# A graph layer: table of normed node features in the chip's memory, gathered through four slots

## Chip, core and metric

The kernel runs on one core of one Trainium2 chip. The metric is the device time of one execution in microseconds (us). TensorE is called PE here, VectorE DVE, ScalarE ACT, GpSimd POOL, and SyncE, which issues most transfers, SP.

## What is computed

A graph layer over 12,500 nodes of 64 features and 200,000 edges of 64 attributes, in float32. Edges come sorted by `dst`.

```python
h = jnp.maximum(_layernorm(x, axis=-1), 0.0)
# in the layer, with x = h, row, col = src, dst:
msg = jnp.concatenate([x[row], edge_attr], axis=1)
msg = _mlp(msg, w1_0, b1_0, w1_1, b1_1, w1_2, b1_2, g1, be1, w1_o, b1_o)
agg = jax.ops.segment_sum(msg, col, num_segments=x.shape[0])
h = jnp.concatenate([x, agg, u[batch]], axis=1)
return x + _mlp(h, w2_0, ..., w2_o, b2_o)
# and outside: x = x + that
```

`_mlp` is three products with bias and relu, a layer norm over the 64 features, and an output product with bias.

## The kernel before

**Stages.** A short preparation (constants, indices turned into tables `src_tab` and `dst_tab`, folded weights), then a loop over 196 groups of 1,024 edges, then a stage over 13 pairs of node blocks, which runs the second `_mlp` and writes the result.

**A group.** POOL issues eight indirect transfers (line 376), each of which fetches 128 rows of the raw `x` from the chip's memory, by the indices in `idx`, into one of two slots of `raw`. The last group has four. DVE takes the statistics of the gathered rows (618) and of the third layer's output of the group before (628), builds the one-hot matrix that assigns 128 edges to a window of 64 nodes (635), runs a chain of small steps for both statistics together (642 to 684, with the square root on ACT, 244), subtracts the mean from the raw rows (655, which frees the slot through `s_free`) and applies relu and scale (688). So the layer norm of a node's features is computed anew for each of its edges. PE then turns these rows (864) and the edge attributes (849), multiplies three layers (874 and 876, 897, 859), turns the third (870) and sums the centred outputs into node windows with the one-hot matrix (885). ACT applies bias and relu (443, 457, 474), copies the turned rows (447, 464) and centres and scales (`cen`, 452). DVE adds the four windows into `node_in` (610).

**Order.** It is written out by hand, one program for each engine, bound by counting semaphores. Three groups are in work at once: in iteration i, PE opens group i, ends the third layer of i-1 and sums i-2. A gather into a slot waits for the indices (`s_ix`, waited for with a constant) and for `s_free` of the slot. DVE writes the indices for the group after next in the middle of its iteration (649).

**The nodes' part in the loop.** In 52 of the iterations DVE also norms two tiles of 128 nodes (622, 659, 692) and adds the normed to the raw features in `xn` (696).

**After the loop.** POOL adds the output bias `bo_all` to all of `xn`, in 13 instructions (410), and later adds `xn` to each scaled result (415). DVE meanwhile goes on with the last groups.

## Time and profile before

| | us |
|---|---|
| median of three runs (2187.95 to 2189.77) | 2188.02 |
| span of the profiled execution, first to last instruction | 2170.2 |
| first gather starts | 5.48 |
| last gather starts | 2036.88 |
| first node matmul starts | 2081.12 |
| POOL busy | 1569.5 (72%) |
| PE busy | 1633.8 (75%) |
| DVE busy | 1315.9 (61%) |
| ACT busy | 1184.9 (55%) |

The profile is of one execution; 17.8 us of the median lie around its span. An engine's rows in order of time give start, duration, and in brackets the idle time before it and what the profile thinks ended it. That releaser is inferred from semaphore events that fall near the end of the wait, so it can be an event that the engine did not wait for. A busy share is a mean over stages with different limits, and idle time of an engine that is not the limit costs nothing.

### The profile page before, as it was taken

How to read it: one execution, taken by the hardware profiler on the slowest of the kernel's cores; microseconds unless marked ns; L12 is line 12 of the kernel's file. 1: busy time of each engine (PE TensorE's matmuls, PEld its weight loads, DVE VectorE, ACT ScalarE, POOL GpSimd, SP SyncE). 2: the span in 40 equal slices, each digit the busy share in tenths (PEclk: the TensorE clock that was granted, in tenths of full speed). 3: DMA queues.
4: the chain of work that ended last, by engine and by line, in shares of the span. 5: the costliest groups of instructions: out<-in, count | busy, mean ns of one | idle time of the engine just before them, and what ended most of it. 6: DMA issues, size and time to landing. Idle time of an engine off the chain costs nothing.

```text
span 2170.2 us, 34525 instructions
## 1 busy us (share of the span) xinstructions
PE 1633.8 (75%) x7556; PEld 910.8 (42%) x7556; DVE 1315.9 (61%) x7403; ACT 1184.9 (55%) x2873; POOL 1569.5 (72%) x1607
## 2 busy tenths in 40 slices
PE   5777877767777778677776787787777877777587
PEld 3344444434443344344443444444434444443244
DVE  6666666666656555565565555655655556556745
ACT  4556666556565555555555555555555555555443
POOL 7777777777777777777777777777777777777702
PEclk8988888898889888988889888888888888889789
DMA  5211111121112221222222212222222122222001
GB/s 146 55 49 49 50 48 52 48 52 50 49 50 52 52 50 50 52 52 50 50 50 54 50 50 50 54 50 49 50 54 50 50 51 53 50 50 54 22 17 43
DMA packets 163365, 111.39 MB, mean 51 GB/s; under 512 B 30384, under 2 KB 138196, under 8 KB 163348
## 3 DMA queue, kind: packets, MB, share of 16 engines
q0 software_dynamic: 50048, 51.35, 11.2%
q1 hardware_dynamic: 113156, 59.23, 9.4%
q10 hardware_dynamic: 144, 0.63, 0.1%
q8 instruction: 6, 0.10, 0.0%
q14 instruction: 11, 0.09, 0.0%
HBM read 107.89 MB, written 3.20 MB: 51 GB/s over the span
## 4 chain that ended last, share of the span: by engine, by line
POOL 29%; DVE 29%; DMA 19%; issue 17%; PE 4%; ACT 1%; POOLq 0%; SPq 0%; DVEq 0%; ACTq 0%
POOL raw L376 29%; DMA raw<-in_x_dram,idx 18%; DVE bn L628 8%; DVE bn L618 8%; DVE rows L655 5%; DVE st L642 1%; DVE idx L649 1%; DVE st L240 1%; DVE st L643 1%; DVE onehot L635 1%; PE l L955 1%; PE l L962 1%; DVE st L646 1%; PE l L967 1%; PE tb L978 1%
## 5 line engine op out<-in xcount | busy, mean ns | idle before, releaser
L376 POOL DMA_INDIRECT raw<-in_x_dram,idx x1564 | 1534.7, 981 | 499.9 <-issue 446.6
L618 DVE BATCH_NORM_STATS2 bn<-raw 128x6 f32<-128x64 f32 x1564 | 217.3, 212 | 759.1 <-DMA raw<-in_x_dram,idx 758.2
L859 PE MATMUL l<-h,w 128*128 128x512 f32 x392 | 296.4, 847 | 452.7 <-ACT h L474 451.8
L244 ACT ACTIVATE st<-st,eps 128x18 f32<-128x18 f32 (+2 forms) x211 | 65.1, 308 | 496.1 <-DVE st L240 493.3
L859 PEld LDWEIGHTS l<-h,w 128*128 128x128 f32 x392 | 68.7, 220 | 613.9 <-ACT h L474 612.2
L443 ACT ACTIVATE h<-l,w 128x512 f32<-128x512 f32 x196 | 134.5, 686 | 314.0 <-PE l L859 314.0
L874 PE MATMUL l<-xT,w 128*128 128x512 f32 x392 | 271.5, 782 | 0.0
L885 PE MATMUL agg<-onehot,cen 128*64 128x64 f32 x3128 | 224.5, 225 | 23.5 <-ACT cen L452 22.1
L452 ACT ACTIVATE cen<-t2b,shift,rstd 128x63 f32<-128x63 f32 x780 | 239.8, 422 | 2.7 <-DVE shift L684 2.7
L452 ACT ACTIVATE cen<-t2a,shift,rstd 128x63 f32<-128x63 f32 x784 | 241.1, 422 | 0.0
L885 PEld LDWEIGHTS agg<-onehot,cen 128*64 128x64 f32 x3128 | 197.4, 138 | 61.7 <-ACT cen L452 44.1
L897 PE MATMUL l<-h,w 128*128 128x512 f32 x392 | 220.2, 643 | 0.4 <-ACT h L457 0.3
L864 PEld LDWEIGHTS ta<-ident,rows 128*128 128x128 f32 x782 | 130.9, 189 | 205.8 <-DVE rows L688 179.8
L876 PE MATMUL l<-xT,w 128*128 128x512 f32 x392 | 211.9, 622 | 0.0
L864 PE MATMUL ta<-ident,rows 128*128 128x128 f32 x782 | 180.7, 375 | 22.5 <-DVE rows L688 22.4
L610 DVE TENSOR_TENSOR node_in<-node_in,agg 64x64 f32 x782 | 155.7, 199 | 23.4 <-PE agg L885 2.6
L457 ACT ACTIVATE h<-l,w 128x512 f32<-128x512 f32 x196 | 138.6, 707 | 53.6 <-PE l L876 53.0
L876 PEld LDWEIGHTS l<-xT,w 128*128 128x128 f32 x392 | 91.6, 234 | 135.8 <-issue 124.9
L849 PEld LDWEIGHTS tb<-ident,rows 128*128 128x128 f32 x782 | 98.6, 142 | 108.8 <-issue 107.9
L447 ACT ACTIVATE xT<-ta 128x512 f32<-128x512 f32 x196 | 116.7, 595 | 46.9 <-PE ta L864 46.8
L474 ACT ACTIVATE h<-l,w 128x512 f32<-128x512 f32 x196 | 133.1, 679 | 4.5 <-PE l L897 3.1
L688 DVE SCALAR_TENSOR_TENSOR rows<-rows,rstd 128x512 f32<-128x512 f32 x196 | 133.9, 683 | 0.2
(145 smaller groups left out, 2054.8 us busy)
## 6 DMA issues: line engine op xcount, KB each, us to landing
rows<-in_edge_attr_dram SPq DMA_DIRECT2D x195, 256.0 KB, 2.9
raw<-in_x_dram,idx POOLq DMA_INDIRECT x1564
xn<-in_x_dram SPq DMA_DIRECT2D x6, 512.0 KB
out_dram<-res SPq DMA_DIRECT2D x12, 256.0 KB, 2.1
nat<-in_src_dram SPq DMA_DIRECT2D x1, 768.0 KB
nat<-in_dst_dram SPq DMA_DIRECT2D x1, 768.0 KB
w<-in_weights_dram ACTq DMA_DIRECT2D x1, 614.0 KB, 4.2
rows<-in_edge_attr_dram SPq DMA_DIRECT2D x1, 64.0 KB
```

The lines of the kernel that those rows point to most:

```text
L376: pool.indirect_dma_start(out=raw[:, k, j, :], out_offset=None, in_=x, in_offset=bass.IndirectOffsetOnAxis(ap=idx[:, k, j:j + 1], axis=0)) ...
L452: last = act.activation(cen[:, k, q, 0:H - 1], ps_t2[k][:, q * H:(q + 1) * H - 1], ACT.Identity, scale=rstd[:, 1 - k, OUT_T + q:OUT_T + q ...
L457: act.activation(h0[:, 0:n], ps_l0[:, 0:n], ACT.Relu, bias=bias1[:, 0:1]).then_inc(s_h0, 1)
L610: nc.vector.tensor_tensor(win, win, ps_agg[0:H, k * AW + c * WIN:k * AW + (c + 1) * WIN], ALU.add).then_inc(s_add, 1)
L618: last = nc.vector.bn_stats(bn[:, RAW_T + q, :], raw[:, j, q, :])
L628: last = nc.vector.bn_stats(bn[:, OUT_T + q, :], ps[:, q, :])
L859: pe.matmul(ps_l2[:, 0:m], wl2[:, :], h1[:, 0:m], start=True, stop=True).then_inc(s_l2, 1)
L864: last = pe.transpose(ps_ta[:, c * P:(c + 1) * P], rows[:, k, 0, 2 * c:2 * c + 2, :].rearrange("p t d -> p (t d)"), ident[:, :])
L874: pe.matmul(ps_l0[:, 0:n], wl0e[:, :], xT[:, GROUP // 2:GROUP // 2 + n], start=True, stop=False)
L876: pe.matmul(ps_l0[:, 0:n], wl0h[:, :], xT[:, 0:n], start=False, stop=True).then_inc(s_l0, 1)
L885: last = pe.matmul(ps_agg[0:H, o:o + WIN], cen[:, k, 2 * c + t, :], onehot[:, k, 2 * c + t, :], start=(t == 0), stop=(t == 1))
L897: pe.matmul(ps_l1[:, 0:n], wl1[:, :], h0[:, 0:n], start=True, stop=True).then_inc(s_l1, 1)
```

## The change

- **Table.** Before the first gather, all 12,500 nodes are normed once, in four batches of six or seven blocks of 512 nodes: DVE takes the statistics (`table_stats`) and does about half of the norming (`table_norm`), ACT does twelve tiles of each batch, and SP writes `relu(layernorm(x))` to a table in the chip's memory. POOL waits for the whole table and then gathers from it.
- **Four slots.** `raw` and `idx` have four slots. A gather waits for its indices (`s_idx`) and for PE's turn of the group four before (`s_tra`). Indices are staged by DVE three groups ahead.
- **Loop.** PE turns the gathered rows straight from `raw`. DVE no longer touches them: the statistics are those of the third layer alone (8 columns in place of 18). The one-hot matrix is built at the head of a DVE iteration, and the window adds come at its end. PE opens a group first and multiplies the attributes before the third layer. PE's sums wait for DVE's adds of the group before.
- **Nodes.** In 25 of the iterations (every fourth) ACT copies a block of the table for PE to turn, and DVE adds the normed features and then the output bias to `xn`, each in one instruction. The 13 adds on POOL after the loop are gone.
- **Preparation.** POOL zeroes `node_in` in place of ACT and DVE; the index tables pass three banks in place of seven; the loops' bodies hold four groups in place of two.

```diff
+    RING = 4
...
+    BATCHES = [(0, 6), (6, 12), (12, 18), (18, NBLK)]
+    ACT_SHARE = 12
...
+    table = nc.dram_tensor("feature_table", [N, H], f32, kind="Internal").ap()
...
+            for m, (b0, b1) in enumerate(BATCHES):
+                sp.wait_ge(s_pln, m + 1)
+                sp.wait_ge(s_plna, m + 1)
+                fb = min(b1, NBLK - 1)
+                sp.dma_start(node_rows(table, b0, fb), hs[:, b0 * HALF:fb * HALF, :].rearrange("p (b t) d -> p b (t d)", t=HALF)
+                             ).then_inc(s_tab, 16)
...
+            pool.memset(node_in[0:H, :], 0.0)
+            pool.memset(node_in[H:P, NBLK * NODES:AGGW], 0.0).then_inc(s_zeron, 1)
...
-                        out=raw[:, k, j, :], out_offset=None, in_=x,
+                        out=raw[:, k, j, :], out_offset=None, in_=table,
...
-            with pool.Fori(1, GROUPS // 2 - 1) as v:
-                for k in range(2):
-
-                    pool.wait_ge(s_ix[k], 16)
-                    pool.wait_ge(s_free[k], v)
+            pool.wait_ge(s_tab, 16 * (len(BATCHES) + 1))
...
+                    pool.wait_ge(s_natm, 2)
+                    pool.wait_ge(s_tra, taken)
+                    pool.wait_ge(s_idx, staged)
                     gather(k, TILES)
...
-            pool.wait_ge(s_xs, PARTS)
             for q in range(PAIRS):
-                xq = xn[:, q * TILES:(q + 1) * TILES, :]
-                pool.tensor_tensor(xq, xq, bo_all[:, :].unsqueeze(1).to_broadcast([P, TILES, H]), ALU.add).then_inc(s_xhb, 1)
-            for q in range(PAIRS):
-                pool.wait_ge(s_xhb, q + 1)
                 pool.wait_ge(s_nscaled, q + 1)
...
+            for m, (b0, b1) in enumerate(BATCHES):
+                lo, hi = b0 * HALF, b1 * HALF
...
+                root_step(P, nst[:, :, lo:hi]).then_inc(s_proot, 1)
+                act.wait_ge(s_pshift, m + 1)
+                for t in range(lo, lo + ACT_SHARE):
+                    last = act.activation(hs[:, t, :], xn[:, t, :], ACT.Relu, scale=nrstd[:, t:t + 1],
+                                          bias=nshift[:, t:t + 1])
+                last.then_inc(s_plna, 1)
...
+            def table_stats(m):
+                b0, b1 = BATCHES[m]
+                lo, hi = b0 * HALF, b1 * HALF
+                dve.wait_ge(s_x[m], 16 * (1 + (b1 == NBLK)))
+                for t in range(lo, hi):
+                    last = nc.vector.bn_stats(nbn[:, t, :], xn[:, t, :])
+                link(last)
+                mean_steps(link, nbn[:, lo:hi, :], nst[:, :, lo:hi])
+                var_step(nst[:, :, lo:hi]).then_inc(s_pvar, 1)
+
+            def table_norm(m):
...
+                dve.wait_ge(s_proot, m + 1)
+                rstd_steps(link, nst[:, :, lo:hi], nrstd[:, lo:hi])
...
+                link(nc.vector.tensor_tensor(hs[:, mine:hi, :], xn[:, mine:hi, :],
+                                             nst[:, 1, mine:hi].unsqueeze(2).to_broadcast([P, n, H]), ALU.subtract))
+                nc.vector.scalar_tensor_tensor(hs[:, mine:hi, :], hs[:, mine:hi, :], 0.0,
+                                               nrstd[:, mine:hi].unsqueeze(2).to_broadcast([P, n, H]),
+                                               ALU.max, ALU.mult).then_inc(s_pln, 1)
...
-                if gathered is not None:
-                    nc.vector.tensor_tensor(rows[:, j, 0, 0:raws, :], raw[:, j, 0:raws, :],
-                                            st[:, 1, RAW_T:RAW_T + raws].unsqueeze(2).to_broadcast([P, raws, H]),
-                                            ALU.subtract).then_inc(s_free[j], 1)
...
+                    xb = xn[:, bass.ds(nodes * HALF, HALF), :]
+                    nc.vector.tensor_tensor(xb, xb, hs[:, bass.ds(nodes * HALF, HALF), :], ALU.add).then_inc(s_xs, 1)
...
+                    nc.vector.tensor_tensor(xb, xb, bo_all[:, :].unsqueeze(1).to_broadcast([P, HALF, H]),
+                                            ALU.add).then_inc(s_xbo, 1)
...
-                if gathered is not None:
-                    nc.vector.scalar_tensor_tensor(rows[:, j, 0, 0:raws, :], rows[:, j, 0, 0:raws, :], 0.0,
-                                                   rstd[:, k, RAW_T:RAW_T + raws].unsqueeze(2).to_broadcast([P, raws, H]),
-                                                   ALU.max, ALU.mult).then_inc(s_norm, 1)
...
+                if opens:
+
+                    pe.wait_ge(s_gath[slot], landed)
+                    for c in range(chunks_in(i)):
+                        last = pe.transpose(ps_ta[:, c * P:(c + 1) * P],
+                                            raw[:, slot, 2 * c:2 * c + 2, :].rearrange("p t d -> p (t d)"), ident[:, :])
+                    last.then_inc(s_tra, 1)
```

The head of POOL's gather loop, two slots before (`L376` is one indirect transfer):

```order
L376 DMA raw<-in_x_dram,idx 128x64 [waits s_free0,s_ix0]
L376 DMA raw<-in_x_dram,idx 128x64 x7
L376 DMA raw<-in_x_dram,idx 128x64 [waits s_free1,s_ix1]
L376 DMA raw<-in_x_dram,idx 128x64 x7
L383 REGISTER_ALU
L383 COMPARE_AND_BRANCH
```

and the same place now, the first two of four slots:

```order
L348 ISA
L338 DMA raw<-feature_table,idx 128x64 [waits s_idx,s_tra,s_natm]
L338 DMA raw<-feature_table,idx 128x64 x7
L350 ISA
L338 DMA raw<-feature_table,idx 128x64 [waits s_idx,s_tra,s_natm]
L338 DMA raw<-feature_table,idx 128x64 x7
```

The release of a slot moved from DVE (`s_free`) to PE (`s_tra`), and a register instruction stands between the slots.

DVE's loop without nodes, before, from the one-hot matrix to the step that frees the slot:

```order
L635 TENSOR_TENSOR onehot<-iota,dst_tab 128x512
L641 ISA
L642 TENSOR_TENSOR st<-bn 128x18 [waits s_st]
L643 TENSOR_TENSOR st<-bn 128x18
L644 REGISTER_ALU
L645 SCALAR_TENSOR_TENSOR st<-st,bn 128x18 [waits s_st]
L646 SCALAR_TENSOR_TENSOR st<-st 128x18
L649 ISA
L649 COPY idx<-src_tab 128x8
L652 REGISTER_ALU
L240 SCALAR_TENSOR_TENSOR st<-st 128x18 [waits s_st]
L655 TENSOR_TENSOR rows<-raw,st 128x512
```

and the head of an iteration of that loop now (`TENSOR_LOAD` reads the four window bases into registers):

```order
L665 ISA
L546 ISA [waits s_gath3]
L546 COPY idx<-src_tab 128x8
L586 ISA
L586 TENSOR_LOAD base_row
L587 ISA
L601 ISA
L601 TENSOR_TENSOR onehot<-iota,dst_tab 128x512
L608 BN_STATS bn<-t2b 128x6 [waits s_t2]
L608 BN_STATS bn<-t2b 128x6 x7
```

The one-hot matrix and the staging of indices stand ahead of the statistics, right behind the window adds of the iteration before; the wide steps on gathered rows are gone.

POOL's end, before (`res` is a pair's result):

```order
L399 COMPARE_AND_BRANCH
L398 UNCONDITIONAL_BRANCH
L410 TENSOR_TENSOR xn<-xn,bo_all 128x512 [waits s_xs]
L410 TENSOR_TENSOR xn<-xn,bo_all 128x512 x12
L415 TENSOR_TENSOR res<-res,xn 128x512 [waits s_nscaled,s_xhb] x13
```

and now:

```order
L371 DMA slow_raw<-in_x_dram,slow_idx 64x64 [waits s_f_in,s_natm]
L368 REGISTER_ALU
L368 COMPARE_AND_BRANCH
L367 UNCONDITIONAL_BRANCH
L378 TENSOR_TENSOR res<-res,xn 128x512 [waits s_nscaled] x13
```

Nothing of POOL's own stands any more between the last gather and the results.

## Rows read from the trace of the kernel before

**Rows 1.** The page's part 4: shares of the chain that ended last.

```profile
POOL 29%; DVE 29%; DMA 19%; issue 17%; PE 4%; ACT 1%; POOLq 0%; SPq 0%; DVEq 0%; ACTq 0%
```

**Rows 2.** The page's part 5: line | busy us, mean ns | idle.

```profile
L376 POOL DMA_INDIRECT raw<-in_x_dram,idx x1564 | 1534.7, 981 | 499.9 <-issue 446.6
```

**Rows 3.** All gathers: ns (least/median/greatest), first and last start.

```profile
L376 POOL DMA_INDIRECT raw<-in_x_dram,idx x1564: 938/944/2782, 5.5 to 2036.9; - x196
```

**Rows 4.** Timeline of POOL, mid-loop: start, us, operation [idle <-releaser].

```profile
1000.08 0.94 POOL L376 DMA_INDIRECT raw<-in_x_dram,idx  x1 [0.30 <-issue]
...
1005.07 1.18 POOL L376 DMA_INDIRECT raw<-in_x_dram,idx  x1 [0.30 <-issue]
1006.55 0.94 POOL L376 DMA_INDIRECT raw<-in_x_dram,idx  x1 [0.30 <-DVE rows L655]
```

**Rows 5.** Timeline of DVE, the same group.

```profile
1002.47 1.11 DVE L618 BATCH_NORM_STATS2 bn<-raw 128x6 f32<-128x64 f32 x8 [4.04 <-DMA raw<-in_x_dram,idx]
...
1004.55 0.67 DVE L635 TENSOR_TENSOR onehot<-iota,dst_tab 128x512 f32<-128x512 f32 x1
...
1005.76 0.69 DVE L655 TENSOR_TENSOR rows<-raw,st 128x512 f32<-128x512 f32 x1
```

**Rows 6.** Timeline of POOL, at the start.

```profile
0.75 0.31 POOL L352 MEMSET nat<- 128x256 int32 x1 [0.29 <-POOLq L1021]
...
5.48 1.10 POOL L376 DMA_INDIRECT raw<-in_x_dram,idx  x1 [2.12 <-DMA idx<-in_src_dram]
...
48.20 2.78 POOL L376 DMA_INDIRECT raw<-in_x_dram,idx  x1 [0.30 <-issue]
```

**Rows 7.** Timeline of DVE, at the start.

```profile
8.46 1.09 DVE L562 CAST natf<-nat 128x1792 f32<-128x1792 int32 x1
...
48.15 2.02 DVE L709 SCALAR_TENSOR_TENSOR nat<-natf 128x1792 f32<-128x1792 f32 x1
```

**Rows 8.** Timeline of POOL, around the last gather.

```profile
2036.88 1.07 POOL L376 DMA_INDIRECT raw<-in_x_dram,idx  x1 [0.30 <-issue]
2037.97 15.87 POOL L410 TENSOR_TENSOR xn<-xn,bo_all 128x512 f32<-128x512 f32 x13
```

**Rows 9.** Timeline of DVE, after the last gather.

```profile
2037.44 16.44 DVE L240 SCALAR_TENSOR_TENSOR st<-st 128x18 f32<-128x18 f32 x1
...
2080.25 0.56 DVE L610 TENSOR_TENSOR node_in<-node_in,agg 64x64 f32 x2 [2.63 <-PE agg L885]
```

**Rows 10.** Timeline of PE, last groups, first node matmul.

```profile
2033.00 0.60 PE L849 MATMUL tb<-ident,rows 128*128 128x128 f32 x4
2033.96 1.15 PE L885 MATMUL agg<-onehot,cen 128*64 128x64 f32 x16 [0.35 <-ACT cen L452]
...
2064.29 1.12 PE L859 MATMUL l<-h,w 128*128 128x512 f32 x2 [0.78 <-ACT h L474]
...
2081.12 1.97 PE L955 MATMUL l<-node_in,w 128*64 128x512 f32 x4 [1.01 <-DVEq L783]
```

**Rows 11.** Timeline of ACT, last groups.

```profile
2030.95 0.60 ACT L447 ACTIVATE xT<-ta 128x512 f32<-128x512 f32 x1 [0.22 <-PE ta L864]
2031.45 2.46 ACT L452 ACTIVATE cen<-t2b,shift,rstd 128x63 f32<-128x63 f32 x8
...
2065.45 0.69 ACT L443 ACTIVATE h<-l,w 128x512 f32<-128x512 f32 x1 [1.22 <-PE l L859]
```

**Rows 12.** Timeline of PE, mid-loop, granted clock 0.50.

```profile
1007.30 1.66 PE L859 MATMUL l<-h,w 128*128 128x512 f32 x2 [2.15 <-ACT h L474]
```

**Rows 13.** Timeline of DVE, chain of the last node pair.

```profile
2156.82 0.21 DVE L233 TENSOR_TENSOR st<-bn 128x8 f32<-128x8 f32 x1
...
2159.01 0.69 DVE L807 TENSOR_TENSOR res<-ta,rstd 128x512 f32<-128x512 f32 x1
```

**Rows 14.** The page's part 6: KB each, us to landing.

```profile
out_dram<-res SPq DMA_DIRECT2D x12, 256.0 KB, 2.1
```

**Rows 15.** Stretch: length, busy us by engine, PEclk, DMA share, GB/s.

```profile
4.00:9.00 5.00, 0.00 (x0) 0.00 (x0) 5.00 (x4) 5.00 (x11) 2.91 (x3) 1.00 1.10 318
```

More of the change, by code:

```diff
@@ L154, in gnn_layer @@
         s_w, s_base = sem("s_w"), sem("s_base")
-        s_x = sem("s_x")
+        s_x = [sem(f"s_x{m}") for m in range(len(BATCHES))]
         s_const = sem("s_const")
@@ L501, in _ @@
[L501 removed]
+            for i in range(GROUPS - 4, GROUPS + 2):
+                edge_iter(i, i % 2, i < GROUPS, i <= GROUPS, True, i + 1 < GROUPS, None, None)
             with act.If(f > 0):
```

536 lines of the change are left out of this document (247 added, 289 removed).

## Prediction

> **What bounds the kernel now.** I read the chain of waits first: POOL and DVE hold 29% each, transfers 19%, and 17% is "issue" [rows 1]. The list of groups by cost says which work that is: one line on POOL, 1,564 gathers, 1,534.7 us busy and 499.9 us idle before them, 446.6 of it with no visible wait [rows 2]. So POOL issues gathers back to back, from 5.48 to 2036.88 us. A median gather takes 0.944 us [rows 3], with 0.30 us to the next [rows 4], a step of 1.244 us, 10.0 us for a group of eight. The 0.30 us is the same at every eighth gather, where slots change and registers are counted up, so the two slots never held POOL up, and neither will four slots or two more register moves for each group give or cost anything. The one row that names DVE as releaser stands at the fourth gather of its eight, not at a slot's first, so it is a coincidence of events.
>
> The mean gather is 981 ns, the median 944: (981 - 944) x 1,564 = **57.9 us of stretched gathers**. The timelines side by side show by what. DVE's one-hot matrix runs from 1004.55 for 0.67 us, to 1005.22; the gather that starts at 1005.07 takes 1.18, 0.24 over the median. The second wide two-input step, 1005.76 to 1006.45, lies between two gather starts and stretches none [rows 4, 5]. At the start a gather of 2.78 us, 1.84 over, begins 0.05 us into a two-input DVE step of 2.02 us [rows 6, 7]. I read that as: a gather waits for a wide two-input DVE step that is under way when it starts, and one that is already running isn't touched. About one gather in a group is stretched so.
>
> Then the tail. The last gather starts at 2036.88, and POOL runs 13 bias adds right behind it, 15.87 us [rows 8]. A tiny DVE step that starts at 2037.44 takes 16.44 us [rows 9]: DVE is locked out until POOL ends. The first node matmul starts at 2081.12 [rows 10], 44.24 us behind the last gather.
>
> PE and ACT aren't the limit. ACT's steps for a group are three of 0.69, two of 0.60 and `cen`, 2.46: 5.7 us [rows 11]. A PE layer takes 1.12 us, and 1.66 where the granted clock was 0.50, which is the 1.2 GHz level [rows 10, 12]. If ACT waited for all three layers with nothing else to do, a group would take 5.7 + 3.4 = 9.1 us at the high level and 5.7 + 5.0 = 10.7 at the low one.
>
> **The change part by part. The table** stands ahead of the first gather, with no cover, since every gather needs all of it. DVE's part of a batch of 24 tiles: 24 statistics at 1.11/8 = 0.139 us, 3.3 [rows 5]; the chain of small steps with the root, 2159.01 - 2156.82 = 2.2 [rows 13]; two wide steps over its 12 tiles, 768 columns, at 1.5 x 0.69, 2.1; together 7.6. Three such batches 22.8; the last, with 28 tiles, 16 of them DVE's, 3.9 + 2.2 + 2.8 = 8.9; and a cast of 1.09 that stands before them [rows 7]: 32.8 us. ACT's twelve tiles, 12 x 2.46/8 = 3.7, run beside that. A batch's write of 256 KB takes 2.1 us to land [rows 14]; the last is 839 KB, and the other 583 KB take 1.8 at 318 GB/s [rows 15]. The first batch of `x`, 786 KB behind 614 KB of weights, arrives after 4.4 + 2.1 = 6.5 us by the same rows. So 6.5 + 32.8 + 2.1 + 1.8 = 43.2, and with four hand-overs between engines at 0.22 [rows 11] the first gather starts at **44 us**, in place of 5.48. Below: the chain's waits for the root are filled by the next batch's statistics, 38. Above: POOL zeroes 13,376 columns at 0.31 for 256 [rows 6], 16 us; if that locks DVE out as the bias adds did, the first wide steps, some 12 us into the span, wait 6 us more, 50.
>
> **The gathers** took 2036.88 - 5.48 = 2031.4. Without the stretched part 1,973.5, and this stays: same count, same rows, same step. What the stretched part becomes is the term that decides. The subtraction and the relu on gathered rows are gone; the one-hot matrix is the one wide two-input step left in each group. It now stands at the head of a DVE iteration, behind the window adds, and so at a fixed distance from the landing of a group. By the durations above that distance is 9.2 to 10.6 us behind a landing, which is some 2.4 us behind the group's last gather start; in that stretch lie about one and a half gather starts, so it can meet one or fall between. Bounds: 0 a group (as the subtraction does now) and 0.47 (twice the row, if node steps meet gathers too). I take **0.24**, the row of this same matrix: 196 x 0.24 = 47, and 1.84 for the check of the indices that remains: 49. The second window add and the node steps, in one iteration of four, are narrower; I put them at nothing beside it.
>
> **The tail.** 44.2 less the lock of 16.4 [rows 9] is 27.8. The last group is half as large, and its rows' statistics 0.56, chain 2.2 and two wide steps 0.35 each leave the path, 3.4: **24.4**, bounds 21 (the chain of the group before goes too) and 26 (the landing would have held DVE until 2039.3 anyway). Late next is the old chain of PE and ACT, three layers and the third layer's norm, then the window adds [rows 9 to 11]. The output adds on POOL remain, and the bias adds now ride in DVE's loop, one narrow step in every fourth iteration, under DVE's idle time (it waited 4.04 us for a landing in the group shown [rows 5]); if that cover were gone each would cost some 0.35 us, 25 of them 9 us.
>
> **The node stage,** 2170.2 - 2081.1 = 89.1, and the 17.8 us around the span keep. Turning indices in three banks, zeroing by POOL and longer loop bodies lie under the table or beside gathers: nothing.
>
> The sum: 44 + 1,973.5 + 49 + 24.4 + 89.1 = 2180.0, with 17.8 outside: **2198 us**, 0.5% above the median of 2188.02. The profiled execution stands to that median by exactly those 17.8. So the change trades 38.5 us more at the start against 19.8 less at the end and 9 less stretching. With a stretched part of 39.2 us (0.20 a group) it comes out even.
>
> **The rivals. One: the one-hot matrix falls between gather starts,** as the subtraction does now. Then about 5 us of stretching remain: 2148.8 + 5 = **2154**, faster. For it: one of the two wide steps of a group missed before, and the wait for landings fixes the place. Against: the same matrix hit in the group shown, and with the average over all groups at 57.9/196 = 0.30 something hit nearly each time [rows 2, 3]. The Trainium skill, "SBUF — State Buffer", section "Who interferes with whom", comes to the same time by another way: a two-input tensor_tensor takes only the read side of the port pair that DVE shares with POOL, and the making of descriptors needs the write side (marked there as inferred), so no gather would wait for the matrix wherever it stands. The 2.78 us gather under a two-input step speaks against it [rows 6, 7], and the measurement decides, so that rule adds nothing to this rival's chance.
>
> **Two: PE and ACT become the bound.** If PE sat at the low level for the whole loop, a group took 10.7 us by the sum above: 195.5 x 10.7 = 2,092 in place of 2,022.5, so 44 + 2,092 + 24.4 + 89.1 + 17.8 = **2267**, slower. It decides from 10.34 us a group on. For it: PE's sums now wait for DVE's adds of the group before, a new wait in the middle of PE's queue, behind which the next group's layers stand. Against: at the high level it is 9.1, and DVE has lost half its work, so the adds come early.
>
> **Three: the tail doesn't shrink.** If DVE's small step was late for a reason other than the lock, 16.4 us come back: **2214**. Against: 15.87 and 16.44 side by side [rows 8, 9].
>
> **How the numbers follow.** Forecast 0.55, with its own range 2169 to 2241 (stretching of 20 to 92 us; start and tail move it by less); rival one 0.28, two 0.10, three 0.07. A measurement can tell about 0.2%, 4.4 us, from no change. The forecast's case lies under 2183.6 where the matrix costs less than 0.18 a group, 0.10 of its 0.55; between there and 2192.4 another 0.08; above, 0.37. Faster 0.10 + 0.28 = 0.38; same 0.08 + 0.01 = 0.09; slower 0.37 + 0.10 + 0.06 = 0.53. The range must hold rival one less its lowest corner and the forecast's, and leaves out rival two: 2148 to 2245.
>
> **What would show it.** The first gather near 44 us; a median gather of 0.944 with 0.30 between, and one gather of 1.1 to 1.4 in each group beside the one-hot matrix; no DVE step of 16 us; the first node matmul about 24 us behind the last gather, and 89 us to the end. A mean gather of 0.95 is rival one. POOL idle before the first gather of a slot, released by PE's turn, is rival two. The prediction is wrong first of all if gathers change their length with the matrix's place otherwise than I read it, and next if the zero fill holds DVE in the table.

## Result: 1.7% faster, where 0.5% slower was forecast

The changed kernel took 2150.49 us (median of 4, 2147.75 to 2153.06) beside 2187.98 for the kernel before (4 runs, 2185.92 to 2189.77): ratio 0.9832, interval 0.9818 to 0.9846. The forecast was 2198, and slower. A second series of runs gave 2150.97 beside 2185.04, ratio 0.9839 (0.9822 to 0.9855). In these two series the kernel before lay at 2185 to 2188; in four others at 2172 to 2175. A near copy of the changed kernel (three landing semaphores, below) took 2149.78 in its one run in one of those four, beside 2173.48, so the gain is 1.1 to 1.7%, by the series. Ratios below are to the kernel before of the same series.

The page of the changed kernel, its chain of waits and the gathers (line, count, busy us, mean ns, idle before them):

```profile
POOL 69%; issue 23%; PE 4%; POOLq 1%; DVE 1%; ACT 1%; DMA 1%; SPq 0%; DVEq 0%; ACTq 0%
...
L338 POOL DMA_INDIRECT raw<-feature_table,idx x1564 | 1512.7, 967 | 510.2 <-issue 472.9
```

Against [rows 1, 2]: POOL holds 69% of the chain and "issue" 23%, so the chain now runs through POOL almost alone. The gathers are busy for 22 us less (1512.7 against 1534.7). Their idle time is 10.3 more, but now it holds the wait for the table. The idle time of the same gathers, by what ended it, answering [rows 3]:

```profile
L338 POOL DMA_INDIRECT raw<-feature_table,idx x1564: 940/944/1907, 49.0 to 2037.1; - x196
...
  DMA feature_table<-hs: 33.9, 1
  PE ta L792: 3.0, 10
```

The wait for the table is one of 33.9 us, so 510.2 - 33.9 = 476.3 lie between gathers. Before, it was 499.9 less the 2.1 ahead of the first gather [rows 6], 497.8: **21.5 us of idle time that the forecast took as fixed are gone**. PE's turn, which frees a slot, is named ten times with 3.0 us, which is ten times the usual 0.30. The last gather starts where it did (2036.88 before), though the first starts 43.5 us later. The end, in order of time (start us, us, engine, line, operation): the last gather, the first node matmul and the last POOL step of the changed kernel, and then the last POOL step of the kernel before:

```profile
2037.10 0.94 POOL L338 DMA_INDIRECT raw<-feature_table,idx  x1 [0.30 <-issue]
...
2062.07 1.98 PE L887 MATMUL l<-node_in,w 128*64 128x512 f32 x4 [1.41 <-DVEq L720]
...
2139.82 1.26 POOL L378 TENSOR_TENSOR res<-res,xn 128x512 f32<-128x512 f32 x1 [2.88 <-DVE res L743]
```

```profile
2159.84 1.26 POOL L415 TENSOR_TENSOR res<-res,xn 128x512 f32<-128x512 f32 x1 [2.85 <-DVE res L807]
```

From the last gather to the first node matmul it is 24.97 us, in place of 44.24 [rows 8, 10]. From the last POOL step to the span's end it is 2145.6 - 2139.8 = 5.8 us, in place of 2170.2 - 2159.8 = 10.4. The sum, term by term:

| us | forecast | changed kernel |
|---|---|---|
| first gather starts | 44 | 49.02 |
| first to last gather, without stretching | 1973.5 | 1951.8 |
| stretched part (busy - 1564 x 0.944) | 49 | 36.3 |
| last gather to first node matmul | 24.4 | 24.97 |
| node stage to the end | 89.1 | 83.5 |
| around the span | 17.8 | 2.15 |
| sum | 2198 | 2147.75 |

### The profile page after: what moved, and what is told of

Read it like the earlier page. It is cut to its first block, busy times and chain, and to the rows that moved or that the text cites. A ratio compares the mean times of both kernels' runs of the same rounds, so it can differ in the third digit from the quotient of the medians.

```text
span 2145.6 us, 31998 instructions
## 1 busy us (share of the span) xinstructions
PE 1527.1 (71%) x7548; PEld 842.8 (39%) x7548; DVE 1006.8 (47%) x5369; ACT 1160.3 (54%) x2904; POOL 1543.4 (72%) x1596
## 4 chain that ended last, share of the span: by engine, by line
POOL 69%; issue 23%; PE 4%; POOLq 1%; DVE 1%; ACT 1%; DMA 1%; SPq 0%; DVEq 0%; ACTq 0%
POOL raw L338 69%; POOLq L350 1%; PE l L887 1%; DVE nbn L511 1%; PE l L894 1%; PE l L899 1%; PE ta L910 1%; PE tb L910 0%; ACT hs L393 0%; POOLq L356 0%; PE t2a L905 0%; ACT cen L422 0%; DMA feature_table<-hs 0%; DMA xn<-in_x_dram 0%; PE agg L828 0%
## 5 line engine op out<-in xcount | busy, mean ns | idle before, releaser
L338 POOL DMA_INDIRECT raw<-feature_table,idx x1564 | 1512.7, 967 | 510.2 <-issue 472.9
L833 PE MATMUL l<-h,w 128*128 128x512 f32 x392 | 279.8, 804 | 22.7 <-ACT h L438 22.7
L608 DVE BATCH_NORM_STATS2 bn<-t2a 128x6 f32<-128x64 f32 x784 | 112.3, 214 | 339.3 <-PE t2a L815 339.3
L792 PE MATMUL ta<-ident,raw 128*128 128x128 f32 x782 | 160.0, 340 | 146.1 <-DMA raw<-feature_table,idx 145.8
L608 DVE BATCH_NORM_STATS2 bn<-t2b 128x6 f32<-128x64 f32 x780 | 111.8, 214 | 310.5 <-PE t2b L815 310.5
L792 PEld LDWEIGHTS ta<-ident,raw 128*128 128x128 f32 x782 | 113.4, 173 | 333.1 <-DMA raw<-feature_table,idx 291.6
L799 PE MATMUL l<-xT,w 128*128 128x512 f32 x392 | 241.8, 704 | 0.0
L819 PE MATMUL l<-xT,w 128*128 128x512 f32 x392 | 216.4, 634 | 0.0
L803 PE MATMUL l<-h,w 128*128 128x512 f32 x392 | 204.8, 605 | 0.7 <-ACT h L440 0.6
L601 DVE TENSOR_TENSOR onehot<-iota,dst_tab 128x512 f32<-128x512 f32 x196 | 135.9, 693 | 118.8 <-issue 118.8
L782 PEld LDWEIGHTS tb<-ident,attr 128*128 128x128 f32 x782 | 99.7, 143 | 107.1 <-issue 106.1
L782 PE MATMUL tb<-ident,attr 128*128 128x128 f32 x782 | 119.3, 276 | 0.8 <-DVEq L572 0.8
```

The costliest lines, as they stand in the source:

```text
L338: pool.indirect_dma_start(out=raw[:, k, j, :], out_offset=None, in_=table, in_offset=bass.IndirectOffsetOnAxis(ap=idx[:, k, j:j + 1], axis ...
L608: last = nc.vector.bn_stats(bn[:, q, :], ps[:, q, :])
L782: last = pe.transpose(ps_tb[:, c * P:(c + 1) * P], attr[:, k, 2 * c:2 * c + 2, :].rearrange("p t d -> p (t d)"), ident[:, :])
L792: last = pe.transpose(ps_ta[:, c * P:(c + 1) * P], raw[:, slot, 2 * c:2 * c + 2, :].rearrange("p t d -> p (t d)"), ident[:, :])
L799: pe.matmul(ps_l0[:, 0:n], wl0e[:, :], xT[:, 0:n], start=True, stop=False)
L803: pe.matmul(ps_l2[:, 0:m], wl2[:, :], h1[:, 0:m], start=True, stop=True).then_inc(s_l2, 1)
```

## What stands around the span

**The kernel before again.** Expected:

> The kernel before, unchanged, for its spans beside its times and a second trace. The forecast added 17.8 us that lay around the span of the one profiled execution. Theory: only about 2.1 us lie around a span, as in the changed kernel (2147.75 against 2145.6); then the spans of these runs are about 2186, and the trace shows more than 57.9 us of stretched gathers (up to 90, if the 0.45 us of the first 613 us holds through the loop). Rival: 17.8 us lie around every span of this kernel; then spans stay near 2170 where times are near 2188.

Measured: 2175.45 us (10 runs), ratio 1.000; the profiled execution took 2176.73 with a span of 2174.5, and in all ten runs 2.2 us lie around the span. So the theory holds for the 2.1 us. The rest of it doesn't: the stretched part is 1538.0 - 1476.4 = 61.6 us, and the spans are near 2173, not 2186. So the 17.8 us of the table of times didn't lie around a span: with 2.2 around it, the profiled execution with its span of 2170.2 took an estimated 2172.4, and was simply a shorter one than the three whose median was shown. What makes this kernel 12 us longer in some series than in others stays open; there is no trace of an unchanged one of the longer kind.

## What a gather waits for

In the changed kernel, the gathers (POOL) and the steps of DVE around two of them, mid-loop, answering [rows 4, 5]:

```profile
1002.24 0.95 POOL L338 DMA_INDIRECT raw<-feature_table,idx  x1 [0.30 <-issue]
1003.50 0.94 POOL L338 DMA_INDIRECT raw<-feature_table,idx  x1 [0.30 <-issue]
...
1012.39 1.43 POOL L338 DMA_INDIRECT raw<-feature_table,idx  x1 [0.30 <-issue]
```

```profile
1002.59 0.69 DVE L601 TENSOR_TENSOR onehot<-iota,dst_tab 128x512 f32<-128x512 f32 x1 [0.66 <-issue]
...
1012.31 0.69 DVE L601 TENSOR_TENSOR onehot<-iota,dst_tab 128x512 f32<-128x512 f32 x1 [0.69 <-issue]
```

In one group the one-hot matrix ran from 1002.59 to 1003.28, between two gather starts, and cost nothing. In the next it began 0.08 us before a gather, which took 0.49 us more. Over the whole loop it covers a gather start in 111 of 195 groups here, and in 175 in the kernel before. At the start, wide DVE steps of equal length over the same index data, first with one wide input and then with two, and the gathers beside them:

```profile
51.18 2.02 DVE L649 TENSOR_REDUCE bad<-nat 128x1 f32<-128x1792 f32 x1 [0.22 <-DVE bo_all L571]
53.23 2.03 DVE L650 SCALAR_TENSOR_TENSOR nat<-nat 128x1792 f32<-128x1792 f32 x1
```

```profile
51.67 0.94 POOL L338 DMA_INDIRECT raw<-feature_table,idx  x1 [0.30 <-issue]
52.92 0.94 POOL L338 DMA_INDIRECT raw<-feature_table,idx  x1 [0.30 <-issue]
54.17 1.91 POOL L338 DMA_INDIRECT raw<-feature_table,idx  x1 [0.30 <-issue]
```

Two gathers start under the step with one wide input (TENSOR_REDUCE) and take 0.94. The one that starts under the step with two takes 1.91. So it isn't the length of a step alone. Nor is it the second wide input alone: in the kernel before, gathers meet a CAST, which has one wide input and a wide result ([rows 7] has the first CAST):

```profile
8.13 1.54 POOL L376 DMA_INDIRECT raw<-in_x_dram,idx  x1 [0.30 <-issue]
...
11.22 1.44 POOL L376 DMA_INDIRECT raw<-in_x_dram,idx  x1 [0.30 <-issue]
```

```profile
10.75 1.09 DVE L564 CAST natf<-nat 128x1792 f32<-128x1792 int32 x1 [1.20 <-DMA nat<-in_dst_dram]
```

The gather at 11.22 starts under a CAST and takes 0.50 us more; in seven traces of the kernel before and its variants such a gather takes 0.49 to 0.66 more. The one at 8.13 had begun 0.33 us before a CAST and takes 0.60 more, so a gather that is already running can be touched too. Two experiments on the matrix alone test place and kind.

**The matrix 0.7 us earlier.**

```diff
                 j = 1 - k
+                if mid:
+                    outs = 2 * chunks_in(i - 1)
+                    nc.vector.tensor_tensor(
+                        onehot[:, j, 0:outs, :], iota[:, :].unsqueeze(1).to_broadcast([P, outs, WIN]),
...
                 if staged is not None:
...
                     dve.reg_load(base_regs, base_row[0:1, bass.ds(a * CPG, CPG)])
...
-                    nc.vector.tensor_tensor(
-                        onehot[:, j, 0:outs, :], iota[:, :].unsqueeze(1).to_broadcast([P, outs, WIN]),
```

> The changed kernel, with the one-hot matrix built directly behind the window adds, ahead of the staging of indices and the reading of window bases (some 0.7 us earlier); nothing else. Theory: a gather waits for a two-input DVE step that is under way at its start; 0.7 us earlier the matrix lies between two gather starts in groups without node work, so the stretched part falls from 37.8 us to under 15, and the time by 20 to 30 us. Rival (the place is without weight, the stretching comes from DVE's load as such): 30 to 45 us stretched, the time within 5 us of the changed kernel.

Measured: 2124.70 us, ratio 0.9773 (0.9757 to 0.9789). The gathers:

```profile
L338 POOL DMA_INDIRECT raw<-feature_table,idx x1564 | 1487.1, 951 | 510.3 <-issue 473.9
```

Stretched: 1487.1 - 1476.4 = 10.7 us (36.3 in the table above), with the same step, the same DVE work and the same count. In this trace a gather still starts under the matrix 69 times, but later in it, and takes 0.11 us more on the mean, where it was 111 times and 0.29. The theory holds; the rival (DVE's load as such) falls. Two gathers of it with the matrix between:

```profile
1003.93 0.94 POOL L338 DMA_INDIRECT raw<-feature_table,idx  x1 [0.30 <-issue]
1005.18 0.94 POOL L338 DMA_INDIRECT raw<-feature_table,idx  x1 [0.30 <-issue]
```

```profile
1004.16 0.69 DVE L581 TENSOR_TENSOR onehot<-iota,dst_tab 128x512 f32<-128x512 f32 x1
```

**The matrix by eight steps with one wide input.**

```diff
-                    nc.vector.tensor_tensor(
-                        onehot[:, j, 0:outs, :], iota[:, :].unsqueeze(1).to_broadcast([P, outs, WIN]),
...
+                    cols = dst_tab[:, bass.ds(i * CPG - CPG, chunks_in(i - 1)), :].rearrange("p c t -> p (c t)")
+                    for q in range(outs):
+                        last = nc.vector.tensor_scalar(onehot[:, j, q, :], iota[:, :], cols[:, q:q + 1], None, ALU.is_equal)
```

> The changed kernel, with the one-hot matrix built by eight steps with one wide input and a scalar per partition, in the same place, in place of one step with two wide inputs. Theory (two inputs from memory are what holds a gather up): stretched part under 8 us, of which 1 to 2 at the check of the indices; time lower by about 30 us. Rival one (any wide DVE step under way holds a gather up): 30 us or more stretched. Rival two (the eight steps run in a mode that takes both ports): more than 37.8 us stretched.

Measured: 2119.34 us, ratio 0.9741 (0.9716 to 0.9766). The gathers:

```profile
L338 POOL DMA_INDIRECT raw<-feature_table,idx x1564 | 1480.4, 947 | 510.3 <-issue 460.1
```

4.0 us are stretched; with the same steps at the head of the iteration (below) it is 5.9. The size is as expected, but that two inputs are what holds a gather up isn't shown by it, since the eight steps are also short. These steps hold a gather too. The eight steps of one group, and a gather that starts while a step of them is under way:

```profile
1888.00 1.39 DVE L603 TENSOR_SCALAR onehot<-iota,dst_tab 128x64 f32<-128x64 f32 x8 [0.68 <-issue]
```

```profile
1888.70 1.03 POOL L338 DMA_INDIRECT raw<-feature_table,idx  x1 [0.30 <-issue]
```

In this trace 15 gathers start with 0.15 to 0.21 us of one such step left, and each takes 0.03 to 0.08 more, which is what is left less some 0.13. For the matrix in one step the same holds: in the group above 0.61 us were left and 0.49 were added. The 69 gathers that start with as much left of a statistics step take no more than 0.01 longer. So each of the eight steps holds a gather for the little that is left of it, and the version gains because its steps are short. What sets a TENSOR_REDUCE or a statistics step apart from the others, no run here shows.

POOL waits for nothing new here: DVE's indices are named 30 times with 9.1 us, the usual 0.30 each. The first node matmul stands 31.3 us behind the last gather, in place of 25: the eight steps are 1.4 us long, and DVE and PE lag a little behind POOL.

The Trainium skill, "SBUF — State Buffer", section "Who interferes with whom", says two things that matter here. That a DVE step with two inputs in SBUF contends with a GpSimd instruction that reads SBUF agrees with the rows above, where a gather reads its indices from the tile `idx`. Its inference that tensor_tensor leaves descriptor generation alone doesn't free a gather, as the prediction read it: 1.43 us under the matrix in place of 0.94, and 26 us of the loop by its place. The measurement decides; whether the reading of the indices or the making of descriptors waits, no run here shows.

## Where the idle time between gathers went

The kernel before has 13 pauses of 1.9 to 2.0 us between gathers, one after each 112. The first of them:

```profile
154.16 0.94 POOL L376 DMA_INDIRECT raw<-in_x_dram,idx  x1 [0.30 <-issue]
157.09 0.95 POOL L376 DMA_INDIRECT raw<-in_x_dram,idx  x1 [1.99 <-issue]
```

Together they are 21.5 us over the usual 0.30. The prediction took them as part of the gathers. The changed kernel has none. The runs of this section look for the part of the change that took them away. One part that the prediction passed over is the landing semaphores, `s_gath`, on which gathers count up when their rows have landed: one for each slot, so two before and four now.

**POOL's loop over four groups, in the kernel before.**

```diff
-            with pool.Fori(1, GROUPS // 2 - 1) as v:
-                for k in range(2):
+            with pool.Fori(0, GROUPS // 4 - 1) as v:
+                for r in range(2):
+                    pool.reg_mov(count, v * 2 + (r + 1))
+                    for k in range(2):
```

> The kernel before, with POOL's gather loop written out over four groups in place of two; slots, waits and DVE as before. The trace of before has 13 gaps of 1.9 to 2.0 us between gathers, one after each 112, always behind the first gather of the loop's body; after has none. Theory: they belong to the loop's body (every seventh pass), so a body of 32 gathers has none and about 22 us (13 x 1.68) are gone: ratio 0.990. Rival: they belong to two slots or to DVE's program: 13 gaps remain, ratio 1.000.

Measured: ratio 0.9998, 13 pauses at the same gathers. The theory falls: it isn't the loop's body.

**The changed kernel once more, with two slots, and without the table.** Expected, in this order:

> The changed kernel, unchanged, beside before and the runs of this call on one chip. Theory and rival alike: ratio 0.983; about 36 us of stretched gathers, no gap of 2 us; the first gather at 49 us, the last at 2037, the first node matmul 25 us behind it.

```diff
-        raw = sb("raw", [P, RING, TILES, H])
+        raw = sb("raw", [P, 2, TILES, H])
...
-                    pool.reg_mov(counts[1], v * RING + (k + 1 - RING))
+                    pool.reg_mov(counts[1], v * RING + (k + 1 - 2))
```

> The changed kernel with two slots of gathered rows in place of four (four of indices, as now; POOL waits for PE's turn of the group two before). Theory of the forecast (slots never held POOL up): time within 4 us of the changed kernel, no POOL idle time released by PE's turn. On the 13 gaps of 2 us in before: if they come with two slots, they are back here, 22 us slower; if they come with the source of the rows or with the wait on the indices, none.

```diff
-                        out=raw[:, k, j, :], out_offset=None, in_=table,
+                        out=raw[:, k, j, :], out_offset=None, in_=x,
...
-            pool.wait_ge(s_tab, 16 * (len(BATCHES) + 1))
             for k in range(RING):
```

> The changed kernel, gathering rows of the raw x and not of the table, so that POOL doesn't wait for the table; it leaves the norming of the gathered rows out (the table is still made and written). Theory: the first gather waits for its indices alone, 44 us in place of 49, so 5 us less; a gather from x costs the same 0.944 us as one from the table. On the 13 gaps of 2 us: back (22 us) if they come with the input as the source, none if not.

Measured: ratios 0.9839, 0.9841 (0.9824 to 0.9857) and 0.9835 (0.9819 to 0.9851), and no pause in any. The repeat has 41 us stretched in place of 36, and its last gather at 2042.3. Two slots of rows do as well as four, as the prediction said, and the source doesn't matter. Without the wait for the table the first gather starts at 43.81 and the span is 6.5 us shorter, though the median is only 2 us lower; the rest of its late start is the wait for indices, which DVE stages behind the table.

**A late start in the kernel before, and two landing semaphores in the changed one.** POOL waits for `s_tabc` before the first gather; and

```diff
-        s_gath = [sem(f"s_gath{k}") for k in range(RING)]
+        s_gath = [sem(f"s_gath{k}") for k in range(2)]
...
-                        in_offset=bass.IndirectOffsetOnAxis(ap=idx[:, k, j:j + 1], axis=0)).then_inc(s_gath[k], 16)
+                        in_offset=bass.IndirectOffsetOnAxis(ap=idx[:, k, j:j + 1], axis=0)).then_inc(s_gath[k % 2], 16)
```

> The kernel before, its first gather held back until the first index table is through its banks. It is for the 13 gaps of 2 us alone, which no body of four groups took away and which neither two slots nor the raw x as source brought back. Theory that they come from gathers that start while POOL's own first instructions have just ended (5 us): no gaps. Rival (they come after each 112 gathers whatever the start): 13 gaps.

> The changed kernel with two slots of rows and two landing semaphores in place of four of each; four slots of indices, as now. For the 13 gaps of 2 us: if they come with how many semaphores the gathers count on, they are back (22 us more, near 2172 by the span); if not, none, and the time is the changed kernel's.

Measured: with the first gather at 13.66 us the kernel before keeps its 13 pauses. With two landing semaphores **the changed kernel has 13 pauses**, after the same gathers as the kernel before. The first of them, and the gathers on its page:

```profile
191.59 0.94 POOL L338 DMA_INDIRECT raw<-feature_table,idx  x1 [0.30 <-issue]
194.45 1.08 POOL L338 DMA_INDIRECT raw<-feature_table,idx  x1 [1.92 <-issue]
```

```profile
L338 POOL DMA_INDIRECT raw<-feature_table,idx x1564 | 1506.0, 963 | 532.2 <-issue 497.2
```

The idle time is 532.2, against 510.8 with two slots and four semaphores: 21.4 more. The one run took 2165.94 with a span of 2164.0, and not near 2172, since 29.6 us are stretched, in place of 40.1 with four semaphores. Its end is long again too: from the last POOL step, 2153.55, to 2164.0 it is 10.4 us.

**Four landing semaphores in the kernel before, three in the changed one.** The first is the other side of the test: rows and indices keep two slots, and gathers of group g count on semaphore g % 4.

```diff
-        s_gath = [sem("s_gath0"), sem("s_gath1")]
+        s_gath = [sem(f"s_gath{k}") for k in range(4)]
```

> The kernel before, with four landing semaphores for its gathers in place of two; two slots of rows and of indices as before, DVE's and POOL's loops written over four groups for it. Theory from the run with two semaphores in the changed kernel: no gap of 2 us between gathers (13 before, 22 us) and a short last stretch after the last POOL step (5.8 us in place of 10.4): 24 to 27 us less, ratio 0.988. Rival (the gaps need something else of the changed kernel too): 13 gaps, ratio 1.000.

> The changed kernel with two slots of rows and three landing semaphores (groups 1 and 3 of each four share one). Four had no gap, two had 13. If the gaps follow from two semaphores alone, none; if from any sharing of one, 13, or some other number that tells the law.

Measured: ratio 0.9887 (0.9871 to 0.9904), forecast 0.988; no pause, and 5.6 us from the last POOL step (2144.47) to the end (2150.1). The gathers of the kernel before, with four semaphores:

```profile
L376 POOL DMA_INDIRECT raw<-in_x_dram,idx x1564 | 1539.2, 984 | 478.4 <-issue 420.3
```

Idle 478.4 in place of 499.9; the stretched part, 62.8, is untouched. Three semaphores in the changed kernel: no pause, and 5.8 us at the end (2149.78 us, one run). So the count of landing semaphores is shown as the cause, on both kernels: two have 13 pauses and the long end, three or four have neither.

It isn't how often one semaphore is counted on, since of the three, one takes every second group, as each of the two does. Nor is it the number of semaphores in the program: the kernel before with four declares 92 and has no pause, the changed one with two declares 95 and has 13. Why two bring POOL to pause after each 112 gathers stays open. And four don't rule out pauses in every program: the first version without a table (last section of runs) has four, and 15 pauses of 0.60 to 1.62 us, one after each 96 gathers, 7.4 us over the usual. One of them:

```profile
1021.21 0.94 POOL L376 DMA_INDIRECT raw<-in_x_dram,idx  x1 [0.61 <-issue]
```

The kernel before with four semaphores took 2149.96 us, as long as the near copy of the changed kernel beside it (2149.78). So there the rest of the change, the table with its late start among it, sums to nothing. The Trainium skill, "DMA: Bandwidth & Descriptors", section "Why a DMA increments its semaphore by 16 and not by 1", asks for one semaphore for each slot in flight, since a shared one can be passed too early; it gives no cost in time, and no run here shows that danger.

## The bias

**In DVE's loop, in the kernel before.**

```diff
                     nc.vector.tensor_tensor(xb, xb, hs[:, k, :, :], ALU.add).then_inc(s_xs, 1)
+                    dve.wait_ge(s_xs, i + 1 - T0)
+                    nc.vector.tensor_tensor(xb, xb, bo_all[:, :].unsqueeze(1).to_broadcast([P, NPT, H]),
+                                            ALU.add).then_inc(s_xhb, 1)
...
-                pool.tensor_tensor(xq, xq, bo_all[:, :].unsqueeze(1).to_broadcast([P, TILES, H]), ALU.add).then_inc(s_xhb, 1)
```

> The kernel before, with one part of the change alone: the output bias added by DVE in the 52 iterations that hold node tiles, the 13 POOL adds behind the last gather gone. Theory: no DVE step of 16 us, the first node matmul some 28 us behind the last gather in place of 44, 14 to 16 us less: ratio 0.993. Rival (the tail waits for something else): 44 us remain, ratio 1.000. If the new DVE step meets gather starts, the stretched part rises by up to 20 us.

Measured: 2168.41, ratio 0.9916 (0.9900 to 0.9933), 29.9 us from the last gather to the first node matmul in place of 44.2 and 45.3 (two traces of the kernel before). The theory holds.

**On POOL again, in the changed kernel.**

```diff
-                    nc.vector.tensor_tensor(xb, xb, bo_all[:, :].unsqueeze(1).to_broadcast([P, HALF, H]),
-                                            ALU.add).then_inc(s_xbo, 1)
...
+                pool.tensor_tensor(xq, xq, bo_all[:, :].unsqueeze(1).to_broadcast([P, TILES, H]), ALU.add).then_inc(s_xbo, 1)
```

> The changed kernel with one part undone: the output bias added by POOL in 13 steps behind the last gather, DVE's step in the loop gone. Theory: DVE is locked out for 16 us while POOL adds, and the first node matmul stands some 40 us behind the last gather in place of 25: 14 to 16 us slower than the changed kernel, ratio to before 0.990 to 0.991.

Measured: 2154.34, ratio 0.9911 (0.9895 to 0.9928), and only 30.6 us in that tail: 5.6 more, not 15. The theory falls in its size. POOL's 13 adds, and three of the small DVE steps beside them:

```profile
2038.72 16.41 POOL L378 TENSOR_TENSOR xn<-xn,bo_all 128x512 f32<-128x512 f32 x13
```

```profile
2041.23 1.24 DVE L624 SCALAR_TENSOR_TENSOR st<-st,bn 128x8 f32<-128x8 f32 x1
2042.50 1.18 DVE L213 SCALAR_TENSOR_TENSOR st<-st 128x8 f32<-128x8 f32 x1
...
2046.16 1.20 DVE L635 TENSOR_SCALAR st<-st 128x8 f32<-128x8 f32 x1
```

Here many small DVE steps, 0.17 us long elsewhere in this trace, take some 1.2 us, about one POOL add (16.41 / 13 = 1.26), so DVE gets its turn again and again while POOL adds. In the kernel before one step waited for all of them, 16.44 us [rows 9]. What decides between the two isn't settled. The change's bias part is so worth 16 us in the program before, and about 5 in its own surroundings (2154.34 against 2149.78, the near copy's one run).

## Versions that beat both

**A shorter start.** Both variants of the matrix, at the head of the iteration, with other batches and earlier loads of attributes:

```diff
-    BATCHES = [(0, 6), (6, 12), (12, 18), (18, NBLK)]
-    ACT_SHARE = 12
+    BATCHES = [(0, 7), (7, 14), (14, 20), (20, NBLK)]
+    ACT_SHARE = [12, 12, 12, 8]
```

> The changed kernel with the one-hot matrix built directly behind the window adds, and a shorter start: batches of 7, 7, 6 and 5 blocks in place of 6, 6, 6 and 7, ACT doing 8 of the last batch's tiles in place of 12, and the first two loads of edge attributes issued ahead of the table's writes in place of behind. Theory: the last write is smaller and has the queue to itself, first gather at 45 to 46 us in place of 49; then the loop as with the matrix moved, 10 to 15 us stretched: ratio 0.975 to 0.977. Rival (the last write isn't what the first gather waits for): 49 us, ratio as before the start was touched (0.977).

> The same, with the one-hot matrix built by eight steps with one wide input, directly behind the window adds. Theory: under 6 us stretched, first gather at 45 to 46 us, ratio 0.972 to 0.975. Rival: the eight steps are longer (1.4 us against 0.69) and hold up the staging of indices, so that POOL waits for DVE for over 10 us and the tail is 30 us or more: ratio above that of the one-step matrix.

Measured: ratios 0.9791 (0.9769 to 0.9813) and 0.9744 (0.9720 to 0.9767), first gather at 47.98 and 48.04 in place of 49: a miss, 1 us. ACT ends its tiles of the last batch at 41.7, as late as with the old batches. With the matrix in one step the shorter start shows no gain in time (2127.83 us, against 2124.70 without it). The eight-step matrix at the head keeps its tail at 22.7 us, against 31.3 in its old place.

**No table at all.** If semaphores, bias and stretching make the gain, the table with its 44 us isn't needed:

```diff
+                    for t in range(outs):
+                        last = nc.vector.tensor_scalar(onehot[:, j, t, :], iota[:, :], cols[:, t:t + 1], None, ALU.is_equal)
...
-                    nc.vector.tensor_tensor(rows[:, j, 0, 0:raws, :], raw[:, j, 0:raws, :],
...
-                    nc.vector.scalar_tensor_tensor(rows[:, j, 0, 0:raws, :], rows[:, j, 0, 0:raws, :], 0.0,
...
+                    for t in range(raws):
+                        last = nc.vector.tensor_scalar(rows[:, j, 0, t, :], raw[:, j, t, :],
+                                                       st[:, 1, RAW_T + t:RAW_T + t + 1], rstd[:, k, RAW_T + t:RAW_T + t + 1],
+                                                       ALU.subtract, ALU.mult)
...
-                    act.activation(xT[:, 0:n], ps_ta[:, 0:n], ACT.Copy).then_inc(s_xa, 1)
+                    act.activation(xT[:, 0:n], ps_ta[:, 0:n], ACT.Relu).then_inc(s_xa, 1)
```

> A version without the table: the kernel before with four landing semaphores, the output bias in DVE's loop, the one-hot matrix by eight one-input steps in DVE's idle time ahead of a landing, and the gathered rows normed by eight steps with a mean and a scale per partition (one wide input), the relu done by ACT when it copies the turned rows. Theory: what the changed kernel gains is semaphores (26), bias (16 to 20) and less stretching (21), none of which needs the table, and the table's start costs 44: first gather at 5 us, under 12 us stretched, no gaps, first node matmul 28 to 32 us behind the last gather: ratio 0.953 to 0.960. Rival (without the table DVE or PE sets the pace): POOL waits for the norm, 10.3 us or more for a group, ratio 0.97 or above.

> The version without the table, with four slots of gathered rows in place of two (indices in two, staged under a semaphore). In lean POOL waited 35.8 us for DVE's norm in the 52 iterations with node tiles, since the slot two groups before wasn't free. Theory: with four slots those waits go and the gathers run back to back (1,957 to 1,965 us from the first to the last): 24 to 32 us less than lean, ratio 0.955 to 0.960. Rival (DVE or PE sets the pace there, and the slots only show it): POOL waits for the indices or the norm as long as before, ratio 0.968 or above, or the tail grows by what the loop gives.

Measured: 2109.34, ratio 0.9703 (0.9687 to 0.9719), and with four slots 2099.98, ratio 0.9672 (0.9656 to 0.9689), the fastest here; they fall short of the 0.953 to 0.960 and 0.955 to 0.960 expected. Gathers of the two, and what ended their idle time:

```profile
L376 POOL DMA_INDIRECT raw<-in_x_dram,idx x1564: 938/944/2657, 5.2 to 1995.1; - x196
...
  DVE rows L682: 35.8, 42
```

```profile
L377 POOL DMA_INDIRECT raw<-in_x_dram,idx x1564: 938/944/2448, 5.5 to 1984.8; - x196
...
  DVE rows L688: 7.9, 26
```

Four slots moved the last gather by 10 us only: 13 waits of 1.1 to 2.8 us remain, all before 590 us, 20 us in all. They aren't the 26 times at which the norm is named above, which are the usual 0.30 each. Ten of the 13 end 0.76 us behind DVE's copy of the indices, which this version keeps in two slots and DVE writes in the middle of its iteration. One of the ten:

```profile
328.34 0.17 DVE L652 COPY idx<-src_tab 128x8 int32 x1
```

```profile
329.26 0.94 POOL L377 DMA_INDIRECT raw<-in_x_dram,idx  x1 [2.61 <-issue]
```

Mid-loop, where DVE has no nodes to norm, that copy ends some 6 us ahead of the gather. Busy time by stretch with four slots (length, PE, PEld, DVE, ACT, POOL, clock, DMA share, GB/s), with nodes and without:

```profile
100.00:500.00 400.00, 286.43 (x1518) 158.91 (x1517) 334.35 (x2048) 240.04 (x569) 290.70 (x307) 0.90 0.20 51
600.00:1900.00 1300.00, 959.32 (x4708) 534.74 (x4704) 1003.01 (x6283) 742.16 (x1829) 982.79 (x1042) 0.91 0.21 53
```

DVE is 84% busy in the first and 77% in the second, so the rival holds in the node iterations, and by its wait for the indices: a late DVE stages them late. Staging them in four slots, as the changed kernel does, or spreading the nodes over more groups wasn't tried.

## Why the prediction was wrong, point by point

- **What bounds the kernel** was right: gathers back to back on POOL, before and after.
- **The first gather**, 44 forecast, 49.02 measured, between its bounds. The zero fill on POOL ran from 3.30 to 14.54 and held DVE nowhere (a step at 10.72 took 0.20 us), so the upper bound's reason fell. DVE's part was summed right: its last step ended at 39.7, and the forecast had 6.5 + 32.8 = 39.3. Two terms failed. ACT's last twelve tiles took 4.09 us and ended at 41.4, 1.7 behind DVE, where the forecast let them run beside it; and the last write, issued from 41.5 us, landed only at 49, 7.5 us where 3.9 were summed.

```profile
3.30 11.24 POOL L333 MEMSET node_in<- 64x13376 f32 x1
```

```profile
10.72 0.20 DVE L207 TENSOR_TENSOR nst<-nbn 128x24 f32<-128x24 f32 x1
```

```profile
38.49 1.22 DVE L527 SCALAR_TENSOR_TENSOR hs<-hs,nrstd 128x1024 f32<-128x1024 f32 x1
```

```profile
37.36 4.09 ACT L393 ACTIVATE hs<-xn,nshift,nrstd 128x64 f32<-128x64 f32 x12 [1.49 <-DVE nshift L523]
```

- **"This stays: same count, same rows, same step"** is the step that failed most. The 1,973.5 us held 22 us of pauses that depend on the landing semaphores. They stood in the trace of before, 13 rows with 1.9 to 2.0 us in place of 0.30; the changed kernel took 1,951.8. This step turned the sign: the forecast had the change 9.7 us slower, and without the pauses alone it would have been 12 faster. "Neither will four slots give or cost anything" is right for the slots and wrong for the semaphores that came with them.
- **The stretched part** was right in its mechanism and mis-sized: 36.3 measured, 49 forecast. The matrix meets a gather start in 111 of 195 groups, neither always (the forecast's case) nor never (rival one), and costs 0.29 us where it does (0.24 forecast). Only the rule behind it was too narrow: a CAST and the TENSOR_SCALAR steps, with one wide input, hold a gather too, and the CAST one that was already running.
- **The tail**, 24.4 forecast, 24.97 measured: right. For the lock it had 16.4, and the kernel before without POOL's adds lost 14 to 15 there.
- **The node stage** wasn't fixed: 4.6 of its 5.6 us went behind the last POOL step, with the semaphores; the other 1.0 us lies ahead of that step.
- **The 17.8 us around the span** were 2.15. The prediction compared a sum from one execution with the median of others. This term stands on both sides, so it put the number off and not the sign: by spans 2180.0 was forecast beside 2170.2, and 2145.6 came.
- **Rival one** gave 2154 for another reason (almost no stretching) than the measured 2150. That 2150.49 still lies in the stated 2148 to 2245 is luck: the low end stood for that missing stretching, and was reached by pauses and a gap around the span that the sum had wrong. **Rivals two and three** didn't come: POOL never waited for PE's turn longer than the usual 0.30, and the tail shrank.

The misses, in us: first gather +5.0, pauses -21.7, stretching -12.7, tail +0.6, node stage -5.6, around the span -15.65. Together -50, from 2198 to 2148.

## What to carry to other kernels

Look at the idle times of the bounding engine one by one, not at their median: 13 rows that differ are a term of the sum, and a term that isn't understood can't be said to stay. Place wide DVE steps with two inputs between gather starts, or cut them into short steps, here eight with a scalar per partition; that gave 1 to 1.5% here for a few lines. Give gathers more than two landing semaphores and look whether pauses go: here that alone gave as much as the whole change. A sum made from one profiled execution is to be compared with that execution's own time, and where it isn't shown, the gap to the median is spread between runs until proven otherwise.

## What wasn't expected of the hardware

- Gathers that land on two semaphores pause for 2 us after each 112, and the program ends 4.6 us later; with three or four they don't, on either kernel. A third program with four has short pauses after each 96.
- A gather that starts under a DVE step with two wide inputs waits for most of what is left of it (0.97 us under a 2.03 us step). A TENSOR_REDUCE of the same length and the statistics steps don't hold it at all, but a CAST with one wide input does (1.44 us in place of 0.94), and so does a TENSOR_SCALAR step, for as little as is left of it.
- POOL's bias adds held one DVE step for 16.44 us in one program, and each of several for about 1.2 us in another.
